# Two-layer transformer block: attention scores from one fp32 copy in four 32-row tiles instead of a stack of bf16 parts

**Profiler page.** One profiled execution on the slowest core, in us unless ns is written; L12 is line 12 of the kernel. 1 busy time (PEld: TensorE's weight loads), 2 busy tenths in 40 slices (PEclk: granted clock), 3 DMA queues, 4 the chain that ended last, 5 costly groups with the idle time before them and its releaser, 6 DMA issues.

```text
span 302.8 us, 4605 instructions
## 1 busy us (share of the span) xinstructions
PE 238.4 (79%) x1621; PEld 131.5 (43%) x1621; DVE 151.5 (50%) x362; ACT 125.2 (41%) x223; POOL 74.2 (24%) x166
## 2 busy tenths in 40 slices
PE   2544799999999997099982999299891999989655
PEld 2433345444446554045551455044451345544334
DVE  3575355665454781165850687355651456331312
ACT  1102010355457458132470449133551547768230
POOL 4348711134434435214221201202001020100000
PEclk9999999999999999755996599755996569999959
DMA  6936633516300005500054006400164000000000
GB/s 151 364 73 71 81 52 58 59 31 65 34 3 3 2 11 64 50 1 2 19 69 37 2 14 64 48 2 3 24 62 41 2 2 20 3 18 0 19 0 17
DMA packets 17939, 12.43 MB, mean 41 GB/s; under 512 B 1247, under 2 KB 17277, under 8 KB 17789
## 3 DMA queue, kind: packets, MB, share of 16 engines
q1 hardware_dynamic: 17917, 12.14, 25.5%
HBM read 4.08 MB, written 0.52 MB: 15 GB/s over the span
## 4 chain that ended last, share of the span: by engine, by line
PE 54%; DMA 16%; SPq 14%; DVE 8%; ACT 4%; issue 3%; POOLq 0%; POOL 0%; ACTq 0%; DVEq 0%
PE bank L544 38%; DMA stacks<-parts 13%; SPq L487 13%; PE bank L672 8%; PE bank L682 3%; DMA x<-in_x 3%; PE bank L588 2%; PE bank L689 1%; DVE rot_b L1024 1%; SPq L456 1%; ACT xmt L783 1%; DVE qk_full L1029 1%; DVE parts L1013 1%; ACT o_t L834 1%; PE bank L637 1%
## 5 line engine op out<-in xcount | busy, mean ns | idle before, releaser
L544 PE MATMUL bank<-stacks 56*128 56x256 bf16 (+3 forms) x512 | 82.2, 301 | 25.5 <-DMA stacks<-parts 24.5
L1049 DVE TENSOR_REDUCE row_max<-bank 128x2 f32<-128x512 f32 (+1 forms) x112 | 74.0, 684 | 47.6 <-PE bank L544 47.4
L827 ACT ACTIVATE probs<-bank 128x512 f32<-128x512 f32 x112 | 63.0, 592 | 48.2 <-PE bank L544 47.6
L544 PEld LDWEIGHTS bank<-stacks 56*128 56x128 bf16 (+1 forms) x512 | 30.8, 101 | 70.3 <-issue 28.1
L672 PE MATMUL bank<-probs,v_sb 128*32 128x256 f32 (+1 forms) x512 | 40.6, 405 | 0.9 <-POOL probs L1215 0.5
L1215 POOL TENSOR_SCALAR_AFFINE_SELECT probs<-probs 128x256 f32<-128x256 f32 (+1 forms) x48 | 23.4, 491 | 57.1 <-ACT probs L827 56.7
L1173 POOL TENSOR_TENSOR rstd<-var_eps,minus_half 128x2 f32<-128x2 f32 x16 | 11.2, 698 | 68.3 <-DVE var_eps L983 53.1
L544 PE MATMUL bank<-mask_bf,ident_bf 128*128 128x128 bf16 (+1 forms) x80 | 23.5, 299 | 5.4 <-DMA stacks<-parts 5.4
L783 ACT ACTIVATE xmt<-bank,add_c,mul_c 128x256 f32<-128x256 f32 x16 | 9.0, 564 | 32.9 <-PE bank L588 27.8
L544 PE MATMUL bank<-xmt,pack_mlp 128*128 128x256 f32 x64 | 18.2, 428 | 3.6 <-ACT xmt L783 1.5
L1204 POOL CAST max_parts<-row_max 128x16 bf16<-128x16 f32 x16 | 3.6, 226 | 70.4 <-DVE row_max L1049 70.4
(11 more groups left out here) (102 smaller groups left out, 285.2 us busy)
## 6 DMA issues: line engine op xcount, KB each, us to landing
stacks<-parts SPq DMA_DIRECT2D x112, 64.0 KB
pack_attn<-in_attn SPq DMA_DIRECT2D x1, 1024.0 KB, 10.3
pack_mlp<-in_mlp SPq DMA_DIRECT2D x1, 768.0 KB, 10.6
pack_layer<-in_layer SPq DMA_DIRECT2D x1, 640.0 KB, 8.4
x<-in_x SPq DMA_DIRECT2D x4, 128.0 KB, 6.3
stacks<-max_rows SPq DMA_DIRECT2D x32, 6.0 KB
out<-x SPq DMA_DIRECT2D x4, 128.0 KB, 1.8
pack_ada<-in_ada SPq DMA_DIRECT2D x1, 384.0 KB, 3.3
```

What stands on the lines that cost most here:

```text
L544: return pe.matmul(o, lhs, rhs, start=start, stop=stop)
L827: act.activation(dst, src, ACT.Exp, scale=SCALE).then_inc(exp_done, 1)
L1049: dve.tensor_reduce(row_max[:, i % 2, s0 // MS, qb, p, s0 % MS:s0 % MS + heads], s_bank[number % S_BANKS][:].rearrange("q (s k) -> q s k", ...
```

**Starting point.**

| | before |
|---|---|
| median of three runs | 302.16 us |
| span of the profiled execution | 302.8 us |
| TensorE busy | 238.4 us, 79% |
| VectorE / ScalarE / GpSimd busy | 151.5 / 125.2 / 74.2 us |
| chain that ended last | TensorE 54%, DMA 16%, sync queue 14%, VectorE 8% |
| mean granted clock, 30 to 120 us | 1.00 |
| the same, four stretches of 30 us from 120 to 240 us | 0.66, 0.77, 0.71, 0.78 |
| the same, 240 to 270 and 270 to 303 us | 0.88, 0.90 |
| stack transfers | 112, 64 KB each, 0.62 us of the sync queue per issue |
| stores of the output | 4, 128 KB each, 1.8 us to landing |

**Reference program.**

```python
# x: (4, 256, 128) f32, cond: (4, 128); 16 heads of 8 in both layers
# layer 0, per batch item
mod = silu(cond) @ Wada + bada                   # six rows: shift, scale, gate, twice
xm = layernorm(x, g1, be1) * (1 + sc_a) + sh_a
q, k, v = heads(xm @ Wqkv)
attn = softmax(where(causal, q @ k.T * 8 ** -0.5, -inf))
x = x + gt_a * ((attn @ v) @ Wproj + bproj)
xm = layernorm(x, g2, be2) * (1 + sc_m) + sh_m
x = x + gt_m * (gelu(xm @ W1 + b1) @ W2 + b2)
# layer 1, per batch item
nx = ada_rmsnorm(x, cond, ...)
q, k, v = heads(nx @ wq + bq), heads(nx @ wk + bk), heads(nx @ wv + bv)
q, k = q * cos + rotate_half(q) * sin, k * cos + rotate_half(k) * sin
x = x + (softmax(q @ k.T / sqrt(8)) @ v) @ wo + bo   # no causal mask
nx = ada_rmsnorm(x, cond, ...)
x = x + gelu(nx @ w_gate) * (nx @ w_up) @ w_down     # 128 -> 512 -> 128
```

**Modification.** q and k of an item are kept in fp32 and copied by one transfer from a dense tile of 128 rows into every fourth row of another, 32 rows per group of heads; the rows between are zero and hold the maximum. A score is one fp32 product over 29 or 30 rows, in one of four row tiles of 32. In layer 0 the mask is written first, one product per bank, and the scores are added to it. The outputs of two heads are paired in 32 rows of one bank, so one copy and four transposes per item take the place of two and eight. The value bias of layer 1 is folded into the output bias. The split into parts is gone, the order of the steps of all engines is new, and the masks of GpSimd on the probabilities cover other groups of heads.

```diff
-GROUPS = [(0, 0), (0, 1), (1, 0), (1, 1), (0, 2), (1, 2), (2, 0)]
-SROWS = NG * HD
-MROWS = SROWS + 3
+NG = NJ = 4
+STEP = 4
+MAX_ROW = STEP * (HD - 1) + 1
...
 def score_units(i):
-    for s0 in range(0, HALF, MS):
+    for n, gs in enumerate(MAX_GROUPS[i]):
         for qb in range(NT):
             keys = (qb + 1) * P if i < B else T
-            n = 512 // keys
-            units += [(qb, p, s, n, keys) for s in range(s0, s0 + MS, n) for p in range(2)]
+            k = min(512 // keys, len(gs))
+            units += [(n, j, qb, gs[at:at + k], keys) for at in range(0, len(gs), k) for j in range(NJ)]
...
-                for g, (pq, pk) in enumerate(GROUPS):
-                    if max(pq, pk) == part:
-                        for p in range(2):
-                            row = 64 * p + g * HD
-                            sp.dma_start(stacks[row:row + HD, b, :, :, :],
-                                         parts[64 * p:64 * p + 64, i % 2, pq:pk + 4:pk + 3 - pq, :])\
-                                .then_inc(stacks_loaded[i], 16)
+                sp.dma_start(qk[0:P:STEP, b, :, :, :], dense[:, i % 2, :, :]).then_inc(spread_done[i], 16)
...
+            def masks(i, n, unit):
+                _, j, qb, gs, keys = unit
+                number = s_number(i, n)
+                bank = free_s_bank(number)
...
+                o = bank[:, 0:len(gs) * keys].rearrange("q (h k) -> q h k", h=len(gs))[:, :, keys - P:keys]
+                mm(o, ident_bf[:], mask_bf[:].unsqueeze(1).to_broadcast([P, len(gs), P]))
...
-                r = slice(64 * p, 64 * p + SROWS)
-                whole = i < B and keys == P
-                if whole:
-                    mm(bank[:].rearrange("q (h k) -> q h k", h=heads), ident_bf[:],
-                       mask_bf[:].unsqueeze(1).to_broadcast([P, heads, P]), stop=False)
-                for k in range(heads):
-                    o = bank[:, k * keys:(k + 1) * keys]
-                    last = mm(o, stacks[r, b, s0 + k, 0, qb * P:(qb + 1) * P], stacks[r, b, s0 + k, 1, 0:keys],
-                              start=not whole, stop=i >= B or (whole and k == heads - 1))
-                    if i < B and not whole:
-                        last = mm(o[:, P:T], ident_bf[:], mask_bf[:], start=False)
+                r = slice(P // NJ * j, P // NJ * j + MAX_ROW)
+                for k, g in enumerate(gs):
+                    last = pe.matmul(bank[:, k * keys:(k + 1) * keys], qk[r, b, g, 0, qb * P:(qb + 1) * P],
+                                     qk[r, b, g, 1, 0:keys], start=i >= B, stop=True,
+                                     skip_group_check=i < B)
...
-            def out_turn(i, qb):
+            def out_turn(i):
...
-                for g in range(4):
-                    last = pe.transpose(bank[:, g * P:(g + 1) * P], o_t[:, i % 2, g, qb * P:(qb + 1) * P], ident)
+                for qb in range(NT):
+                    for pair in range(2):
+                        at = 2 * qb + pair
+                        last = pe.transpose(bank[:, at * P:(at + 1) * P], o_t[:, i % 2, pair, qb * P:(qb + 1) * P], ident)
...
-            def split(step, i):
-                high, middle, low = (parts[:, i % 2, n:n + 4:3, :] for n in range(3))
```

More of the change, by code:

```diff
@@ L87, in score_units @@
     return units
 def prob_units(i):
[L93 to L141, removed]
@@ new lines, in prob_units, with pv_steps @@
+    units = []
+    for n, gs in enumerate(MAX_GROUPS[i]):
+        if i < B:
+            units += [(n, j, 0, gs[at:at + 2], 0) for at in range(0, len(gs), 2) for j in range(NJ)]
+            units += [(n, j, 1, gs, P) for j in range(NJ)]
+        else:
+            units += [(n, j, kb, gs[at:at + 2], 0) for at in range(0, len(gs), 2) for kb in range(NT) for j in range(NJ)]
+    return units
+def pv_steps(i):
+    return [(g, kb) for _, j, kb, gs, _ in prob_units(i) if j == NJ - 1 for g in gs]
@@ new lines @@
+TIMES = {
+    "tensor": {
+        "rows": {0: [3.2]},
+        "mods": {0: [5.5]},
+        "turn1": {0: [7.5], 1: [12.7], 2: [29.7], 3: [48.6], 4: [60.6], 5: [79.8], 6: [98.4], 7: [117.8]},
+        "gates0": {0: [8.8]},
+        "qk": {0: [9.8], 1: [14.2], 2: [32.6], 3: [50.8], 4: [62.6], 5: [81.3], 6: [99.8], 7: [119]},
+        "mask": {0: [11, 11.3, 11.7, 16.3, 17.1, 17.7, 18.4, 19.1, 19.7, 20.4, 21.1, 21.7], 1: [22.4, 23.2, 24.5,
[4 rows of a table added]
+        "scores": {0: [15, 15.4, 15.8, 16.7, 17.4, 18.1, 18.7, 19.4, 20, 20.7, 21.4, 22.1], 1: [22.9, 24.1, 25.2,
[7 rows of a table added]
+        "max_turn": {0: [23.8], 1: [36.2], 2: [54.9], 3: [74.9], 4: [96.5], 5: [112.6], 6: [126.9], 7: [138.6]},
+        "scores_t": {0: [27.5, 28, 28.9, 29.4, 30.2, 30.8, 31.8, 32.3, 33.2, 34, 34.6, 35.5], 1: [40, 42.1, 43.3,
[12 rows of a table added]
+        "times": {0: [37.9]},
+        "out_turn": {0: [40.8], 1: [62.1], 2: [80.8], 3: [99.3], 4: [140], 5: [143], 6: [150.2], 7: [158.9]},
+        "times2": {0: [41.2]},
+        "on_turn": {0: [44.2], 1: [64], 2: [82.7], 3: [101], 4: [146.7], 5: [149.5], 6: [154.6], 7: [164.7]},
+        "proj": {0: [45.5], 1: [65], 2: [84], 3: [102.3], 4: [148.8], 5: [151.6], 6: [156.5], 7: [165.6]},
[3 rows of a table added]
+        "down": {0: [55.6], 1: [75.1], 2: [93.7], 3: [113.2], 4: [163], 5: [168.3], 6: [171.3], 7: [175.7]},
+        "qk_rot": {4: [65.2], 5: [83.5], 6: [101.8], 7: [119.5]},
[5 rows of a table added]
+    },
+    "scalar": {
+        "rows": {0: [3.6]},
+        "affine1": {0: [8.8], 1: [13.1], 2: [30.5], 3: [49], 4: [61.2], 5: [80.5], 6: [99.1], 7: [118.3]},
+        "copy_qk": {0: [10.4], 1: [14.8], 2: [33.4], 3: [51.5]},
+        "copy_v": {0: [12.8], 1: [50], 2: [61.7], 3: [78.4], 4: [88.2], 5: [95.3], 6: [105.8], 7: [142.3]},
+        "move_max": {0: [24.2], 1: [36.7], 2: [55.3], 3: [76.6], 4: [97], 5: [113], 6: [127.4], 7: [139.3]},
+        "exp": {0: [28.1, 28.7, 29.5, 30.1, 31, 31.6, 32.3, 32.9, 33.9, 34.6, 35.2, 36.1], 1: [40.6, 42.7, 43.9,
[7 rows of a table added]
+        "times": {0: [38.4]},
+        "copy_o": {0: [40], 1: [60.7], 2: [80], 3: [98.6], 4: [130.2], 5: [140.7], 6: [149.5], 7: [158.2]},
+        "copy_on": {0: [45], 1: [64.4], 2: [83.5], 3: [101.7], 4: [148.1], 5: [151.1], 6: [156], 7: [165.1]},
[3 rows of a table added]
+    },
+    "vector": {
+        "rows": {0: [4.2]},
+        "stats1": {0: [5.2], 1: [8.7], 2: [12.5], 3: [13.5], 4: [57.2], 5: [76.7], 6: [95.2], 7: [114.8]},
+        "widen_bv": {0: [6]},
+        "centre1": {0: [7], 1: [12.1], 2: [24.2], 3: [25.2], 4: [59.5], 5: [79], 6: [97.6], 7: [117.2]},
+        "mods": {0: [7.6]},
+        "gates0": {0: [11.5]},
+        "gates1": {0: [14.3]},
+        "maxima": {0: [15.5, 16.1, 16.8, 17.5, 18.2, 18.9, 19.5, 20.2, 20.9, 21.6, 22.3, 22.9], 1: [23.6, 24.6, 25.7,
[7 rows of a table added]
+        "times": {0: [39.6]},
+        "normalise": {0: [41.4], 1: [62.8], 2: [81.5], 3: [100], 4: [140.6], 5: [143.7], 6: [150.9], 7: [159.7]},
+        "times2": {0: [42.2]},
+        "add_attention": {0: [46.1], 1: [65.6], 2: [84.4], 3: [102.9], 4: [149.2], 5: [152.1], 6: [156.9], 7: [166]},
+        "stats2": {0: [46.5], 1: [66], 2: [84.9], 3: [104.7], 4: [149.6], 5: [152.5], 6: [157.3], 7: [166.5]},
+        "centre2": {0: [49.3], 1: [69.5], 2: [87.8], 3: [107.5], 4: [151.7], 5: [154.5], 6: [160.5], 7: [168.9]},
+        "add_mlp": {0: [56.8], 1: [76.3], 2: [94.8], 3: [114.4], 4: [164.2], 5: [169.4], 6: [172.4], 7: [176.9]},
+        "rotate0": {4: [63.5], 5: [82.2], 6: [100.8], 7: [119.7]},
+        "rotate1": {4: [67.5], 5: [85.7], 6: [103.2], 7: [120.6]},
+        "bv": {0: [132.1]},
+        "times_up0": {4: [159.1], 5: [163.2], 6: [168.3], 7: [173.6]},
+        "times_up1": {4: [161.8], 5: [167.5], 6: [170.5], 7: [175]},
+    },
+    "gpsimd": {
+        "start": {0: [0]},
+        "clear_qk": {0: [0.2], 1: [4], 2: [8.5], 3: [13]},
+        "set_ones": {0: [2.1], 1: [6.9], 2: [11.4], 3: [26.4]},
+        "cast_ident": {0: [3.8]},
+        "root1": {0: [6.2], 1: [10.7], 2: [15], 3: [24.2], 4: [58.4], 5: [77.9], 6: [96.5], 7: [116]},
+        "cast_mask": {0: [10.4]},
+        "gated": {0: [15.7]},
+        "add_bias1": {0: [24.9], 1: [25.7], 2: [49.8], 3: [66.8], 4: [132.5], 5: [133.3], 6: [149.7], 7: [152.6]},
+        "mask_probs": {0: [28.8, 29.4, 30.1, 30.7, 31.7, 32.3, 33, 33.6, 34.6, 35.3, 36, 36.8], 1: [41.3, 43.4, 44.6,
[4 rows of a table added]
+    },
+    "sync": {
+        "loads": {0: [-2]},
+        "late_loads": {0: [-1]},
+        "spread": {0: [11.1], 1: [15.5], 2: [34.1], 3: [52.2], 4: [69.2], 5: [87.4], 6: [104.9], 7: [122.2]},
+        "place_max": {0: [24.6], 1: [37.1], 2: [55.8], 3: [77.1], 4: [97.4], 5: [113.4], 6: [127.8], 7: [139.8]},
+        "store": {4: [164.7], 5: [169.9], 6: [172.9], 7: [177.4]},
+    },
@@ L266, in programs @@
-    return {engine: sorted(((t + SHIFTS.get(engine, {}).get((step, i, n), 0), step, i, n) for t, step, i, n in steps),
-                           key=lambda x: x[0]) for engine, steps in out.items()}
+    out = {}
```

(225 more changed lines are left out.)

350 lines of the change are left out of this document (122 added, 228 removed), and 75 rows, old and new, of tables (SHIFTS, TIMES).

**Outcome.** The kernel now needs 47.8% more time.

The changed kernel took 454.64 us, median of four runs (444.69 to 465.41), against 303.56 us for the kernel before (301.64 to 319.54). Some executions of either kernel take a few per cent longer at a lower granted clock, and without these (459.23 and 465.41 us here, 319.54 us before) the ratio is 1.478, with a 95% interval from 1.456 to 1.499. The forecast was 274 us. Its granted clock was 0.628, and that of the shortest 0.660, so its absolute times are some 5% above the shortest. The main readings rest on differences far beyond that.

A forecast was written before the change was run, and what follows sets the result against it. TensorE was taken to bound the middle of the kernel, busy for 79% of the span. From 302 us: -30 waits, +38 fp32 scores, -18 clock, -8 masks, -6 output turns, 4 for the earlier start: 274 us, range 249 to 300.

The forecast's parts named there:

- this price: Score products on TensorE: fp32 instead of bf16 raises the scores from 82.2 us to 120 us, 38 us more.
- the overlap: Score products on TensorE: only neighbours on different row tiles overlap, about 0.5 us for a unit of two 256-column heads.
- the clock: Between 120 and 240 us: the low granted clock follows the transfer waits; keeping TensorE busy gives 18 us back.
- the score term: Scores on TensorE: 192 units at 0.5 us plus 32 at 0.75 us, 120 us, 38 us more.
- the 120 of the sum: Scores on TensorE: the 120 us expected for all fp32 score units, entering the sum as plus 38 us.
- The waits for the 14 transfers of an item: TensorE's longest waits, 29.9 us in five, for the stack transfers; nearly all should go, minus 30 us in the sum.
- the one transfer in their place: Per item: one spread of 256 KB replaces the 14 stack transfers and is expected to take 3 us.
- the 34 us forecast: TensorE's waiting: 30 us from the transfer waits and 4 us from the earlier start of the first scores.
- Output turns: Output turns on TensorE: half of their 13.1 us goes, minus 6 us in the sum.
- Masks: Masks on TensorE: about 8 us of them goes, minus 8 us in the sum.
- The route to slower: Scores: row tiles don't overlap, 448 products at 550 ns cost 246 us, kernel about 395 us; slower by over 2%: 0.12.
- the forecast path: Whole kernel: row-tile neighbours overlap and waits go, giving 274 us; faster by over 2% at 0.80.

**Why the prediction was wrong.**

**The main cause.** The score products went from bf16 to fp32, and TensorE, which was already the engine that set the end, took far longer for them: 280.6 us busy instead of 82.2, against a rise of the whole span of 160.9 us (302.8 to 463.7). With the same tiles and the same order of steps, but bf16 products, the kernel took 247.03 us, and its scores 71.9 us. The changed kernel took 454.64 us. At the same half clock, a unit of two products of 256 columns took 2.07 us in fp32 and 0.60 us in bf16. The prediction saw this price and put it too low in two places, the overlap and the clock.

**The size of the score term.** The prediction took 120 us for the scores, 38 more than before. It assumed that a unit of two heads of 256 columns would cost 0.5 us, as its second product would run beside the first product of the next unit on another row tile. In the trace a unit between products over all rows took 1.13 us at the full clock and 2.07 us at half. Only where units on different tiles followed each other at the full clock was the price as assumed: four of them in 1.92 us, 0.48 us each. Of the 112 score units in the program, 53 are followed at once by a product over all 128 rows (a mask, the product with v, a turn) and 16 by a unit on the same tile, so 43 had such a neighbour behind them; of the 112 transposed ones it was 38. The idea that tiles can share was right, and the order of this kernel mostly doesn't let them. With the products of two score units in turn, two units took 2.08 us together at half clock, and the kernel 374.52 us. Of the Trainium skill, the page "TensorE: Matmul & The Clock Gate", in its table "Why this matters for your kernels", says that a small contraction costs the same time as a full one and that the gain lies in tiles that run concurrently. The trace agrees to within a tenth: 1.13 us for 29 rows, 1.03 us for 128. Of the Trainium skill, the page "TensorEngine Tiling (Array Packing)", under Key Properties, says that a change of the tiling mode drains the engine. The trace agrees: at the full clock, a unit over 29 rows overlapped the product over all rows behind it by 0.07 us, and with the scores taken over all rows, which leaves no mode to change, a unit overlapped its mask by 0.16 us.

**The clock, with the wrong sign.** The prediction had the low clock follow from the waits for transfers, and gave 18 us back for a TensorE kept busy. The waits went, TensorE was 97% busy, and the mean granted clock fell from a listed 0.87 (nearer 0.82, by the last section) to 0.628. With every score product taken over all 128 rows instead of 29 or 30, otherwise the same products in the same order, the clock was 1.00 throughout the scores and the kernel took 335.61 us, without any tile running beside another. So the low clock came with products on row tiles that use a quarter of the rows, not with idle time. It came in bf16 too, at a mean of 0.777. Without the mask products, it fell in the middle of 10.7 us of such products with nothing between them. The Trainium skill, in the page "TensorE: Matmul & The Clock Gate", Part 1, has the gate follow how busy TensorE is; by this the clock should have risen. A TensorE busy for 8.00 of 8.00 us at 0.50 disagrees, if busy is read as the profile counts it, and the measurement decides. The trace of the kernel before could have warned of it: from 204 to 210 and from 234 to 246 us, TensorE was busy all the time at 0.50:

```profile
204.00:210.00 6.00, 6.00 (x36) 2.29 (x34) 4.63 (x14) 2.69 (x5) 0.89 (x2) 0.50 0.01 4
```

**How the two share.** At the full clock, over all rows and without overlap, the scores cost 216.7 us, 97 more than the 120 of the sum. The step from there to 280.6 is what the half clock added, less what the tiles shared; no run separates the two. The slower clock also stretched the products that the change left mostly alone: all of TensorE's busy time but scores, masks and output turns was 119.6 us before, 139.8 us in the changed kernel, and 83.1 us in the run at the full clock. Even with the clock full, fp32 without overlap would have made the kernel slower than before, 335.61 against 301.90 us beside it.

**What held.** The waits for the 14 transfers of an item, 29.9 us, are gone, and the one transfer in their place lands in 2.4 us where 3 was estimated. TensorE's idle time fell from 64.4 to 16.0 us, more than the 34 us forecast; part of that is a slower TensorE hiding the waits, as with bf16 products 23.9 us of it stayed. Output turns fell from 13.1 to 8.2 us (6 was forecast, 4.9 came). Masks gave 4.4 us of the 8. The sum of these is 57.7 us, and most of it came in the bf16 run too; it was outweighed more than three times by the 198.4 us of the scores.

**The route to slower.** The prediction named it, row tiles that don't overlap, with 246 us for the scores and 395 us in all, at a chance of 0.12. (The other terms of its own sum, with 246 us for the scores, give 400.) The first half of it is mostly what happened; what it missed was the clock, which was at half for most of the span. The prediction had priced the forecast path at the full clock without asking what the new products themselves do to it.

**What stays open.** How the clock depends on the rows between 29 and 128 was not measured, nor whether it is the rows in use or the row tile as such that counts. Nor was a kernel run in which both kinds of scores share tiles, so how far overlap alone could bring the time down isn't known.

**What to carry to other kernels.**

When a change trades transfers for arithmetic on the engine that already sets the end, price the arithmetic first, by a record of the same type and width standing alone. Overlap between row tiles has to be read out of the order of issue: here two products shared only where they stood next to each other on different tiles. A small contraction can have a second price, the clock: here it was at half for most of a span in which TensorE was 97% busy, so a high busy share is no sign that the clock will be full.

**What was not expected of the hardware.**

- The granted clock was 0.628 at 97% busy with products over 29 or 30 rows, 0.762 when the score units were issued two at a time, and 1.00 with 128 rows.
- Taking products of the same number and width over four times the rows made the kernel faster, 335.61 against 454.64 us. Its scores are sums of four heads, so it shows a cost and is no replacement.
- The clock row can't be taken alone. In the kernel before, it reads 1.00 from the start to 124 us, but the same products took longer before some 63 us than behind it: one bf16 product over 56 rows and 256 columns 0.39 us and then 0.28, one fp32 product over 128 rows and 256 columns (two records) 1.17 us and then 0.67:

```profile
36.01 0.39 PE L544 MATMUL bank<-stacks 56*128 56x256 bf16 x1
38.05 1.17 PE L544 MATMUL bank<-xmt,pack_early 128*128 128x256 f32 x2
...
64.57 0.28 PE L544 MATMUL bank<-stacks 56*128 56x256 bf16 x1
...
90.04 0.67 PE L544 MATMUL bank<-xmt,pack_layer 128*128 128x256 f32 x2 [0.42 <-ACT xmt L783]
```

So some 30 us of the stretch from 30 to 120 us, listed with a clock of 1.00, ran at the lower level. Counted at half, they bring the mean of that kernel from 0.87 to about 0.82, an estimate. From 36 to 60 us TensorE was busy all the time in it, which is one more stretch of a busy engine at half clock.
